# A graph-attention and mixture-of-experts kernel: 128-row bias operands, the hidden product moved ahead of a split, and a reordered router stage

## The diff under test

- Bias operands `brow` and `selx` go from 48 rows (40 used) to 128 rows; the float32 rows are built in the buffer of raw chunk 31, which is loaded only once they are read.
- The output bias is loaded earlier; POOL adds it to tile 0 ahead of the rest, and makes the router's constants before the attention heads.
- The router's products take the rows centred and multiplied by `ln_g` (`u`); the scale 1/sigma is applied to the logits, and `ln_b @ router_w` (`bw`) is computed by PE and added. The router of tile t-1 stands at k-step 2 of tile t's second half instead of 6.
- The second normalisation, `z`, is made by ACT in place of DVE. Weight loads around it are in a new order, and those of the later chunks wait for the first gather.
- Six matmuls without use follow the last router product.
- The token list of expert 0 is made and gathered alone, then that of expert 1; columns for rows and gates are computed inside expert 0. Half of expert 0's token scaling goes from ACT to DVE.
- In an expert, the hidden product and its clip stand ahead of the fourth split instead of behind it.

```diff
-            brow = sb(ffn, "brow", [48, 2 * D], F32R)
+            brow = sb(ffn, "brow", [P, 2 * D], F32R)
-            selx = sb(ffn, "selx", [48, 3, P], F32R)
+            selx = sb(ffn, "selx", [P, 3, P], F32R)
...
-            for c in (GNN_CHUNKS + 2, GNN_CHUNKS + 3):
+            for c in (GNN_CHUNKS + 2, GNN_CHUNKS + 4, GNN_CHUNKS + 5):
                 load(c)
+            sp.wait_ge(rows_ready, 1)
+            load(GNN_CHUNKS + 3)
             for t in range(NT):
                 sp.wait_ge(z_ready, t + 1)
                 sp.dma_start(zbuf[t * P:(t + 1) * P, :], xf[:, t, :]).then_inc(z_stored, 16)
-                load(GNN_CHUNKS + 4 + t)
+                if t == 1:
+                    load(GNN_CHUNKS + 6)
+                    sp.wait_ge(var_ready, 2 * NT)
+                    load(LNB_FREE)
+            sp.wait_ge(gathered[0], 16)
...
+            def add_bias(t):
+                pool.tensor_tensor(xres[:, t, :], xres[:, t, :], bob, ALU.add).then_inc(resid_ready, 1)
             pool.wait_ge(resid_in, 16 * 6)
+            add_bias(0)
+            pool.wait_ge(o_ready, HEADS)
+            pool.memset(brow_f[:, :], 0.0).then_inc(rows_in, 1)
+            for t in range(1, NT):
+                add_bias(t)
...
+                if t == NT - 1:
+                    split_hi(32)
+                act.wait_ge(fr_ready, 2 * t + 2)
+                act.activation(xf[:, t, :], xf[:, t, :], ACT.Identity, scale=fr[:, t, 6:7], bias=fr[:, t, 5:6]).then_inc(z_ready, 1)
-                for c in ((29, 30), (31,), (32,))[t]:
+                for c in ((29, 30), (31,), ())[t]:
                     split_hi(c)
...
             for t in range(NT):
+                dve.wait_ge(resid_ready, t + 1)
...
+                centre(t, 0)
                 link(dve.tensor_scalar(a, v, EPS, EPS, ALU.add, ALU.mult))
                 dve.tensor_tensor(b, a, v, ALU.add).then_inc(var_ready, 1)
-                link(dve.scalar_tensor_tensor(out=xf[:, t, :], in0=xres[:, t, :], scalar=mean, in1=lngb[:, :],
-                                              op0=ALU.subtract, op1=ALU.mult))
+                centre(t, 1)
+                if t == NT - 1:
+                    dve.wait_ge(bw_ready, 1)
+                    link(dve.tensor_copy(bw, B[2][:, NE:2 * NE]))
+                    for r in range(NT - 1):
+                        scale_logits(r)
...
-                dve.wait_ge(xf_turned, 2 * t + 2)
-                dve.tensor_scalar(xf[:, t, :], xf[:, t, :], fmv[:, t, 2:3], fr[:, t, 6:7], ALU.subtract, ALU.mult).then_inc(z_ready, 1)
...
-                if e == 1:
-                    dve.wait_ge(tok_summed, 2)
-                    dve.tensor_copy(slot_tok[:, 0:2], B[2][:, 0:2]).then_inc(tok_ready, 1)
+                if e < 2:
+                    dve.wait_ge(tok_summed, e + 1)
+                    dve.tensor_copy(slot_tok[:, e:e + 1], TOK_BANK[e][:, e:e + 1]).then_inc(tok_ready, 1)
...
                 if e + 1 < NE:
                     tokens_lo(e + 1, (e + 1) % 2)
-                if nxt[3]:
-                    split_lo(nxt[3])
                 dve.wait_ge(silu_done, e + 1)
                 dve.wait_ge(chunk_used, up_chunks(e) + 4)
...
                 link(dve.tensor_tensor(hh[:, :], B[0], sg[:, :], ALU.mult))
                 dve.tensor_scalar(hh[:, :], hh[:, :], 10000.0, -10000.0, ALU.min, ALU.max).then_inc(h_ready, 1)
-                for k in nxt[4:6]:
+                for k in nxt[3:6]:
                     if k:
                         split_lo(k)
...
+            def keep_busy(times):
+                for _ in range(times):
+                    pe.matmul(B[1][:, 0:P], ident[:, :], ident[:, :], start=True, stop=True)
...
-                        elif k == 6 and h == 1:
+                        elif k == 2 and h == 1:
                             router(t - 1)
...
+            for k in range(KT):
+                ins = pe.matmul(B[2][:, NE:2 * NE], lnbc[:, k:k + 1].to_broadcast([P, P]), rws[:, k, :], start=k == 0, stop=k == KT - 1)
+            ins.then_inc(bw_ready, 1)
             router(NT - 1)
+            keep_busy(6)
...
-                pe.matmul(bank, selx[0:40, e % 3, :], brow[0:40, cols], start=True, stop=False)
+                pe.matmul(bank, selx[:, e % 3, :], brow[:, cols], start=True, stop=False)
```

More of the change, by code:

```diff
@@ L104, in raw_loads, with gnn_ffn @@
     return sum(1 for p in range(c + 1) if RAW[p] == RAW[c])
-def gnn_ffn(nc, x, src, dst, ety, srcb, dstb, ew, wg, bcols, bo, lng, lnb, rw, egc, ebc, wf, b1, b2, be, out):
+def gnn_ffn(nc, x, src, dst, ety, srcb, dstb, ew, wg, bcols, bo, lng, lnb, lnbc_in, rw, egc, ebc, wf, b1, b2, be, out):
     ctx = ExitStack()
@@ L145, in gnn_ffn @@
                 later = sb(early, "later", [P, WIN * P], F32)
+                cols = sb(early, "cols", [P, 3, EG], I32)
+                colf = sb(early, "colf", [P, 6, EG], F32)
+                bits = sb(early, "bits", [P, 2, EG], I32)
+                ewb = sb(early, "ewb", [P, 4, 4], F32)
             k_hi = sb(gnn, "k_hi", [P, KT, N], F32R)
@@ L162, in gnn_ffn @@
             lngb, lnbb = raw5[:, 0:D], raw5[:, D:2 * D]
-            x2c = sb(ffn, "x2c", [P, CW], F32)
-            sg = sb(ffn, "sg", [P, CW], F32)
+            x2sg = sb(ffn, "x2sg", [P, 2 * CW], F32)
+            x2c, sg, bob = x2sg[:, 0:CW], x2sg[:, CW:2 * CW], x2sg[:, 0:D]
             with ExitStack() as last:
@@ L176, in gnn_ffn @@
             raws = [raw[:, j, :] for j in range(3)] + [sb(ffn, f"raw{s}", [P, CE], F32)[:, :] for s in (3, 4)]
+            brow_f = raws[4]
             hi += [sb(ffn, "hi4", [P, CE], F32R), over_wo_hi]
             lo += [sb(ffn, "lo4", [P, CE], F32R), over_wo_lo]
-            with ExitStack() as rowbuild:
-                brow_f = sb(rowbuild, "brow_f", [48, 2 * D], F32)
             with ExitStack() as experts:
@@ L183, in gnn_ffn @@
             xfb = sb(ffn, "xfb", [P, NT + 1, D], F32)
-            xf, bob = xfb[:, 0:NT, :], xfb[:, NT, :]
-            brow = sb(ffn, "brow", [48, 2 * D], F32R)
+            xf, u = xfb[:, 0:NT, :], xfb[:, NT, :]
+            brow = sb(ffn, "brow", [P, 2 * D], F32R)
             with ExitStack() as router:
@@ L207, in gnn_ffn @@
             over_cols = sb(ffn, "over_cols", [P, 2, KT], F32)
+            lnbc, bw = over_cols[:, 0, :], over_cols[:, 1, :]
             rows_u = sb(ffn, "rows_u", [P, 2, NT], U32)
@@ L245, in gnn_ffn @@
         slot_oh_ready, tok_summed, tok_ready, rows_u_ready = sem("slot_oh_ready"), sem("tok_summed"), sem("tok_ready"), sem("rows_u_ready")
+        u_ready, bw_ready, dve_scaled = sem("u_ready"), sem("bw_ready"), sem("dve_scaled")
         gathered, sel_set = [sem("gathered0"), sem("gathered1")], sem("sel_set")
@@ L299, in gnn_ffn @@
         SUM_BANKS = [(0, 1), (5, 6), (2, 7)]
+        LOGITS = [B[0][:, 0:NE], B[0][:, NE:2 * NE], B[3][:, 4 * NE:5 * NE]]
+        TOK_BANK = [B[2], B[4]] + [B[7]] * (NE - 2)
         def banks(group):
@@ L353, in _ @@
                 sp.dma_start(xres[:, t, :], xv[:, t, :]).then_inc(resid_in, 16)
-            for a, b in ((lngb, lng), (lnbb, lnb)):
+            for a, b in ((bob, bo), (lngb, lng), (lnbb, lnb)):
                 sp.dma_start(a, b.partition_broadcast(P)).then_inc(resid_in, 16)
-            sp.wait_ge(o_ready, HEADS)
-            sp.dma_start(bob, bo.partition_broadcast(P)).then_inc(resid_in, 16)
             sp.wait_ge(rows_in, 1)
+            for a, b in ((rws[:, :, :], rw), (lnbc, lnbc_in), (egb[:, 0, :, :], egc), (egb[:, 1, :, :], ebc)):
+                sp.dma_start(a, b).then_inc(ffn_in, 16)
             for r in (0, 32):
@@ L375, in _ @@
             stores = 0
-            for c in range(LNB_FREE, CHUNKS):
+            for c in range(XF_FREE, CHUNKS):
                 if stores < LAST[0] and c == min(f0(stores + 2) + 8, CHUNKS - 1):
@@ L441, in _ @@
             pool.dma_start(mask8[:, :, :], mask_rows).then_inc(mask_in, 16)
[L444 to L453, removed]
             link(pool.memset(sels[:, :], 0.0))
@@ L470, in _ @@
                       allow_small_or_imprecise_dtypes=True).then_inc(ffn_consts, 1)
-            pool.wait_ge(resid_in, 16 * 6)
-            for t in range(NT):
[L473 to L478, removed]
+            for h in range(HEADS):
+                for i in range(NT):
+                    if i < 2:
+                        pool.wait_ge(inverse_ready, 2 * h + i + 1)
+                    pool.tensor_scalar(pr[:, h % 3, i, :], pr[:, h % 3, i, :], rinv[:, h % 3, i:i + 1], None,
+                                       ALU.mult).then_inc(normalised, 1)
+            def add_bias(t):
+                pool.tensor_tensor(xres[:, t, :], xres[:, t, :], bob, ALU.add).then_inc(resid_ready, 1)
+            pool.wait_ge(resid_in, 16 * 6)
+            add_bias(0)
[3 more added lines that the diff above has]
+                add_bias(t)
+            for t in range(NT):
+                pool.wait_ge(var_ready, 2 * t + 1)
+                pool.tensor_tensor(fr[:, t, 4:5], fr[:, t, 0:1], halfneg, ALU.pow).then_inc(fr_ready, 1)
```

(106 more changed lines are left out.)

31 lines of the change are left out of this document (6 added, 25 removed).

## The computation

```python
x = x + gnn(layernorm(x), edges, ...)            # ends with  out @ wo.T + bo
x = x + ffn(layernorm(x))

def ffn(x):
    xf = layernorm(x) * ln_g + ln_b
    logits = xf @ router_w                        # (384, 8)
    scores, idx = top_k(logits, 2)
    gate = softmax(scores)                        # spread into gates_e (384, 8)
    return sum(gates_e[:, e, None] * expert(xf, e) for e in range(8))

def expert(x, e):
    x = layernorm(x) * eg[e] + eb[e]
    x1 = x @ W1[e] + b1[e]                        # 1024 -> 512
    x2 = clip(x @ W2[e] + b2[e], -20, 20)
    hidden = clip(x1 * (x2 * sigmoid(x2)), -1e4, 1e4)
    return clip(hidden @ Wo[e] + bo[e], -1e4, 1e4)   # 512 -> 1024
```

## Baseline

| what | before |
|---|---|
| time, median of three | 560.31 us |
| the profiled execution: its time, its span | 561.25 us, 559.5 us |
| PE busy, DVE busy, ACT busy over the span | 92%, 71%, 50% |
| granted TensorE clock, 350 to 356 us / 356 to 376 / 376 to 384 / 384 to 520 | 0.60 / 0.50 / 0.84 / 1.00 |
| PE and DVE busy between 420 and 520 us (experts) | 95.7 us, 84.6 us |
| DMA between 420 and 520 us | busy share 0.86, 336 GB/s |
| 24 up matmuls of expert 0 from 382.91 us (chain of waits) | 5.81 us, 0.24 each |
| eight transposes of tile 1's router at 343.13 us (timeline) | 1.03 us |
| start of the hidden product `hh` of two experts in turn | 451.11 us, 472.27 us |

### Profiler output for the unedited kernel

How to read it: one execution, slowest core, us unless ns; L and a number is a source line. 1 busy time by engine, 2 the same in 40 slices (tenths; PEclk the granted TensorE clock), 3 DMA queues, 4 the chain that set the end, 5 groups by cost and what they waited for, 6 DMA issues and landing times.

```text
span 559.5 us, 6816 instructions
## 1 busy us (share of the span) xinstructions
PE 513.0 (92%) x2579; PEld 445.1 (80%) x2579; DVE 394.6 (71%) x643; ACT 282.3 (50%) x407; POOL 187.7 (34%) x161
## 2 busy tenths in 40 slices
PE   3899999999999999899999988459999999999994
PEld 3899889999999999788897766446776776776773
DVE  6657877843344344689886866875897897897995
ACT  3435223334224424688885004336778678678540
POOL 5000323533343330869886712231012022000362
PEclk9999999999999999699999969559999999999988
DMA  8369664234433424010015332386869889878453
GB/s 308 113 261 380 202 241 162 85 144 150 152 122 104 151 83 186 0 42 36 0 68 180 145 114 96 130 300 225 319 236 404 323 313 399 327 284 364 152 187 114
DMA packets 20930, 106.33 MB, mean 190 GB/s; under 512 B 4720, under 2 KB 5104, under 8 KB 11168
## 3 DMA queue, kind: packets, MB, share of 16 engines
q1 hardware_dynamic: 15328, 91.53, 43.6%
q0 software_dynamic: 3696, 7.96, 4.4%
q10 hardware_dynamic: 1872, 6.39, 3.3%
HBM read 98.96 MB, written 6.91 MB: 189 GB/s over the span
## 4 chain that ended last, share of the span: by engine, by line
PE 60%; DVE 19%; ACT 9%; issue 6%; POOL 5%; DMA 1%; ACTq 0%; DVEq 0%; POOLq 0%
PE ps L1098 53%; DVE lo L715 10%; ACT xg L632 3%; PE ps L1160 3%; ACT hi L547 2%; POOL xres L473 2%; PE ps L1201 2%; POOL pr L448 1%; DVE hh L1022 1%; ACT xg_hi L636 1%; DMA xg<-z_rows,slot_tok 1%; PE ps L1194 1%; DVE small L720 1%; ACT sg L641 1%; DVE x2c L1011 1%
## 5 line engine op out<-in xcount | busy, mean ns | idle before, releaser
L715 DVE TENSOR_TENSOR lo<-raw,hi 128x2048 fp32r<-128x2048 f32 x70 | 159.2, 2289 | 60.6 <-ACT hi L547 60.6
L547 ACT ACTIVATE hi<-raw 128x2048 fp32r<-128x2048 f32 x70 | 131.7, 1913 | 75.8 <-PE ps L1098 64.9
L438 POOL DMA_INDIRECT mask_rows<-colf,bits x48 | 56.0, 1167 | 134.7 <-DMA mask_rows<-colf,bits 82.8
L448 POOL TENSOR_SCALAR pr<-pr,small 128x384 f32<-128x384 f32 x48 | 58.9, 1247 | 29.3 <-DVE small L833 29.3
L1098 PE MATMUL ps<-xt_hi,hi 128*128 128x384 f32 x192 | 65.3, 340 | 2.2 <-DVE xt_lo L731 2.2
L1098 PE MATMUL ps<-xt_hi,lo 128*128 128x384 f32 x192 | 65.1, 339 | 0.0
L1098 PE MATMUL ps<-xt_lo,hi 128*128 128x384 f32 x192 | 65.1, 339 | 0.0
L1098 PE MATMUL ps<-hi,xg_hi 128*128 128x512 f32 x128 | 53.1, 415 | 1.5 <-DVE xg_lo L972 1.5
L1098 PE MATMUL ps<-lo,xg_hi 128*128 128x512 f32 x128 | 51.3, 401 | 0.0
L1098 PE MATMUL ps<-hi,xg_lo 128*128 128x512 f32 x128 | 51.2, 400 | 0.0
L1098 PE MATMUL ps<-t_hi,hi 128*128 128x384 f32 x128 | 43.0, 336 | 0.0
(11 more groups left out here) (205 smaller groups left out, 1062.0 us busy)
## 6 DMA issues: line engine op xcount, KB each, us to landing
raw<-in_wf SPq DMA_DIRECT2D x42, 1024.0 KB, 7.7
raw<-in_wg SPq DMA_DIRECT2D x28, 1024.0 KB, 5.6
xfb<-in_wf SPq DMA_DIRECT2D x6, 1024.0 KB, 7.8
src_i<-in_srcb ACTq DMA_DIRECT2D x4, 768.0 KB, 5.0
dst_i<-in_dstb ACTq DMA_DIRECT2D x4, 768.0 KB, 9.3
y_rows<-y SPq DMA_DIRECT2D x6, 512.0 KB, 3.0
xin<-in_x SPq DMA_DIRECT2D x3, 512.0 KB, 4.3
xres<-in_x SPq DMA_DIRECT2D x3, 512.0 KB, 4.2
```

The costliest lines, as they stand in the source:

```text
L438: pool.indirect_dma_start(out=mbuf[:, :], out_offset=bass.IndirectOffsetOnAxis(ap=bits[:, 1, g:g + 1], axis=0), in_=colf[:, 5, g:g + 1], i ...
L448: pool.tensor_scalar(pr[:, h % 3, i, :], pr[:, h % 3, i, :], rinv[:, h % 3, i:i + 1], None, ALU.mult).then_inc(normalised, 1)
L547: act.activation(hi[SLOT[c]][:, :], raws[RAW[c]], ACT.Copy).then_inc(hi_done, 1)
L715: dve.tensor_tensor(lo[SLOT[c]][:, :], raws[RAW[c]], f32(hi[SLOT[c]][:, :]), ALU.subtract).then_inc(lo_done, 1)
```

## A guess before measuring

The prediction took PE to bound both stretches the change touches, with DVE close behind. Output projection 6, last tile 2.5 and experts 8 sum to 16.5 us, so 544 us, range 535 to 552.

## Timing with the edit

Faster: a run takes 2.9% less time than it did.

| what | before | after |
|---|---|---|
| time, median | 560.56 us (559.87 to 560.98, 4 runs) | 544.21 us (543.53 to 544.62, 4 runs) |
| ratio | | 0.9708, 95% interval 0.9691 to 0.9725 |
| span of the profiled execution | 559.5 us | 542.3 us |
| output projection, first to last matmul | 300.84 to 347.94: 47.1 us | 300.34 to 342.63: 42.3 us |
| from there to expert 0's first up matmul | to 373.47: 25.5 us | to 365.87: 23.2 us |

The three stages give 4.8, 2.3 and 7.3 us. Of the 17.2 us between the two spans 0.5 lay ahead of the projection and 2.3 behind the last sums, in the landing of the last store. Behind DVE's last addition that landing took 5.3 us before and 2.9 us after; of the kernels made from the changed one, the one without the idle matmuls took 5.2 us too and the others 2.9 us, so that part isn't put down to the change.

A forecast was written before the change was run, and what follows sets the result against it.

The forecast's parts named there:

- Experts, 8 forecast: Expert loop, period 21.16 us: perhaps 1.2 us saved per expert, 8 us over seven periods.
- PE could give 1.8 us per expert: Experts: PE's possible saving from its 0.83 us wait and four 40-row bias matmuls; DVE, 85% busy, lets perhaps 1.2 through.
- PE bounded this stretch before the change: Experts: PE bounds both stretches that the change touches, with DVE close behind it.
- Projection, 6 forecast: Output projection: tile 0's router loses its wait and slow stretch, about 2.75 + 2.6 us, plus slow matmuls behind; 6 us.
- adding the bias on POOL earlier, transposing the merely centred rows and moving the router four k-steps forward removes the wait: Output projection, tile 0's router: these three edits together remove PE's 2.75 us idle wait and the slow stretch.
- the slow matmuls behind it: Output projection, behind tile 0's router: slow matmuls saved too, on top of about 2.75 + 2.6, taken as 6 us together.
- Last tile, 2.5 forecast: Last residual sum to gather issue, 16 us: DVE ready 3 us earlier, z store takes back one; with the gather 2.5 us.
- A lone gather should undercut 4.49 us: Last tile: gathering one expert's token list alone should take slightly less than 4.49 us.
- Six idle matmuls fill under 1 us: Last tile: the six useless matmuls fill under 1 us, so the slow clock at expert 0's start is expected to stay.
- The third `z` store: Last tile: now behind ACT and a weight load, this store takes back one of DVE's 3 us.
- The way to the other side: Chunk 31's load waits for bias rows, z store queues behind weights, expert 0 starves, splits shift: 564 us; slower 0.05.

## Review

### Why the prediction came out right, and where its terms were off

The forecast was 544 us, as 6 us from the output projection, 2.5 from the last tile and 8 from the experts; the kernel took 544.21 us, against 560.56 before. By the two traces the stages gave 4.8, 2.3 and 7.3 us. These are 14.4 us, 2.1 less than the 16.5 that were added up. That the time was met within 0.3 us is luck: between the two profiled executions 2.8 us more fell away outside the three stages, 2.3 of them in the landing of the last store, which the forecast did not count.

The main cause of the measured outcome is that DVE's program stands in a better order in two places, each worth about 6 us. In the experts, the hidden product now fills a gap in which DVE waited for ACT: with that place alone undone the kernel took 550.38 us, 6.2 us more. In the projection, DVE now reaches its first residual sum in time: with the bias addition late again and the two passes over the bias rows in front of that sum again, the kernel took 550.46 us, 6.3 us more, and the projection 48.4 us in place of 42.3 (47.1 in the kernel before).

*Experts, 8 forecast.* Right in mechanism and nearly in size. It said that PE could give 1.8 us per expert and that DVE would let 1.2 through; the period fell by 1.10, from 21.16 to 20.06 us, and PE now waits up to 0.9 us in each for DVE's split. That held for six periods; the first, 17.6 us in both kernels, gained nothing. One statement was wrong: that PE bounded this stretch before the change. The chain of waits there held no PE; it went clip, SiLU, token scaling and high part on ACT, split on DVE, and back to the clip. How the two parts share the gain came out of three runs. With the new place of the product and 40-row bias operands PE never waited in the middle and set a period of 20.15 us (546.35 us, 2.1 us more than with 128 rows); with 128 rows and the old place the period was 21.12 us, and PE waited 11.1 us in all for the product, twice as long as before the change. So the place gives 1.0 us of the 1.10, and the rows the last 0.1.

*Projection, 6 forecast.* The wait of 2.75 us went, as said; the reason given for it was wrong in part. The step that failed is "adding the bias on POOL earlier, transposing the merely centred rows and moving the router four k-steps forward removes the wait". With POOL's constants and addition late again, and DVE waiting for all three tiles of it, the kernel took 544.82 us, 0.6 us more, which these runs hardly resolve. With DVE's two passes over the bias rows put back in front as well, PE waited 3.12 us for the same centred rows at the earlier k-step, so centring and the earlier k-step together did not cure the wait. Moving the router forward works against the cure: PE comes about 2.8 us sooner (12 matmuls of 0.23 us), which is more than the 2.4 us by which the centred rows were ready sooner behind the projection's start than the normalised ones before. Centring at the old k-step was not run. What the forecast had left out was the two passes that turn the bias rows into their parts. In the old order they stood ahead of DVE's first sum, and beside them POOL's three additions took 11.63 us instead of 8.58, so DVE, which waits for these, began 17.2 us after the attention's end instead of 14.1. Moving the passes back to the front, with the addition late, cost 5.6 us.

The size of this term was off by 1.2 us, since "the slow matmuls behind it" did not all go: after the router of tile 0 the clock fell to 0.50 all the same, and the 45 matmuls up to the next router took 12.14 us, while in the run with the late addition alone, at full clock there, they took 10.57. In that run the slow stretch came behind the next router instead, where 18 matmuls took 5.73 us against 4.26. And the router of tile 1 waits 1.0 us for ACT, which does a weight split ahead of its copy.

*Last tile, 2.5 forecast.* 2.3 us measured, but two terms in it missed. "A lone gather should undercut 4.49 us": it took 4.98. "Six idle matmuls fill under 1 us": they took 2.91 us, as 12 records. What was forecast of them otherwise held: without them the time was 545.1 us (542.82 to 546.62), no difference that these runs resolve, and the clock at expert 0's start was 0.50 either way. The list of expert 0 was written 12.5 us after the last residual sum began, 3.5 sooner than before, where 3 were forecast. The third `z` store took back between 0.6 and 1.2 us, near the one that was forecast: the list stood at 355.20 us, the store had landed at 356.37, and the gather went out at 356.65, 1.45 us behind the list (0.82 before).

*The way to the other side* (chunk 31's late load starving expert 0) did not happen: in expert 0 PE waited for no weight part, only 1.8 us for the low part of the first tokens (1.5 before) and 1.7 for the hidden product.

### What to carry to other kernels

When a wait on one engine is to be removed, list everything that stands ahead of the awaited instruction on the engine that makes it, and also what that work does to the engine beside it: here moving the awaited addition back cost 0.6 us, and moving two passes of other work back as well cost 5.6 more. In a loop over several engines, look for the gap that one instruction leaves while it waits, and put work that is ready into it: 1.15 us of product and clip in a gap of 1.12 us shortened the period from 21.12 to 20.06 us. And see which engine sets the pace once that is done: shorter bias matmuls on PE were worth 0.04 us per period while PE waited for the product, and 0.1 us afterwards, since PE then soon waited for DVE again.

### What the runs showed of the hardware that was not expected

DVE and POOL slowed each other. POOL's three additions took 11.63 us with the two DVE passes beside them, in the kernel before and in the run that put both back, and 8.58 us without; the DVE subtraction took 4.37 us beside them and 2.28 us behind them. The changed kernel has a case of its own: two of POOL's additions beside two weight splits took 7.31 us, where the first had taken 2.41, and the two splits took 6.70 us, against 4.59 before. The Trainium skill's page "SBUF — State Buffer", section "SBUF: two separate sides", says that a DVE instruction with two SBUF inputs and a POOL instruction that reads SBUF take turns at a shared pair of ports; the trace agrees in that both grew, 3.05 us on POOL and 2.09 us on DVE.

A matmul on 40 rows among matmuls on 128 rows cost more here than its columns: 1.73 us against 1.34 us from the transposes in front to the second matmul behind it. The Trainium skill's page "TensorEngine Tiling (Array Packing)", section "Key Properties", says that a change of tiling mode drains TensorE; that the 40-row matmul is such a change is not shown here, but the trace fits it in that this matmul and the two behind it each start later, by 0.39 us together.

The granted clock fell to 0.50 for some 3 us behind the router of tile 0 although PE had waited only 0.25 us there; it had been doing eight transposes and eight products of 8 columns. In the run with POOL's late addition alone the same thing came one router later. What decides at which router it falls stays open.
